# Where a GpSimd weight fill issues its next loads: after each of two subtractions, or both after the second

**Profile.** The page is one execution under the profiler, slowest core; times in us unless marked ns, Lnnn a source line. Parts: engine busy times, 40 slices in busy tenths (PEclk is TensorE's granted clock), DMA queues, the critical chain, the costliest instruction groups (busy, mean ns, idle before and its releaser), DMA issues.

```text
span 898.6 us, 16658 instructions
## 1 busy us (share of the span) xinstructions
PE 777.7 (87%) x4476; PEld 692.0 (77%) x4485; DVE 453.5 (50%) x916; ACT 293.8 (33%) x572; POOL 504.9 (56%) x361
## 2 busy tenths in 40 slices
PE   3565869887996879999999999998899999999991
PEld 3343557676675869999999999997799999889991
DVE  5877977897867763333334334333243333233331
ACT  1425536446451113233233233232133233132230
POOL 1734066074178761150687652685880487888882
PEclk9667979999999899999999999999899999999996
DMA  7439167179233543252456444454553358869999
GB/s 259 148 106 325 47 249 284 48 265 389 72 146 112 205 128 111 83 179 71 147 179 199 147 148 135 147 182 123 185 168 106 115 182 207 181 130 221 216 210 279
DMA packets 68858, 153.54 MB, mean 171 GB/s; under 512 B 6720, under 2 KB 8768, under 8 KB 68832
## 3 DMA queue, kind: packets, MB, share of 16 engines
q0 software_dynamic: 24400, 70.86, 30.2%
q1 hardware_dynamic: 32768, 59.03, 19.3%
q10 hardware_dynamic: 11664, 23.33, 7.1%
HBM read 85.43 MB, written 67.76 MB: 170 GB/s over the span
## 4 chain that ended last, share of the span: by engine, by line
PE 52%; POOL 18%; DVE 13%; issue 5%; DMA 4%; ACT 3%; ACTq 1%; POOLq 1%; SPq 0%; DVEq 0%
PE bank L600 27%; PE bank L617 14%; POOL acc L570 10%; POOL ring_lo L436 4%; PE bank L1013 3%; PE bank L608 2%; PE bank L625 2%; DMA wa<-in_ctx_dram 2%; POOL ring_hi L434 2%; DVE amax L1457 1%; PE bank L710 1%; ACTq L1163 1%; PE bank L728 1%; POOL ring_lo L446 1%; DVE xa L1450 1%
## 5 line engine op out<-in xcount | busy, mean ns | idle before, releaser
L600 PE MATMUL bank<-ring_hi,xr_hi 128*128 x632 | 163.1, 339 | 17.0 <-DVE xr_lo L1920 17.0
L600 PE MATMUL bank<-ring_hi,xr_lo 128*128 x632 | 155.7, 328 | 0.0
L600 PE MATMUL bank<-ring_lo,xr_hi 128*128 x632 | 155.4, 328 | 0.0
L434 POOL CAST ring_hi<-raw 128x1408 fp32r<-128x1408 f32 x34 | 47.0, 1381 | 162.5 <-PE bank L600 152.9
L600 PEld LDWEIGHTS bank<-ring_hi,xr_hi 128*128 128x128 f32 x632 | 110.7, 192 | 25.1 <-issue 18.9
L1069 ACT ACTIVATE ht_hi<-bank 128x384 fp32r<-128x384 f32 x95 | 46.6, 491 | 253.3 <-PE bank L608 253.3
L1929 DVE TENSOR_TENSOR ht_lo<-bank,ht_hi 128x384 fp32r<-128x384 f32 x79 | 44.1, 558 | 154.3 <-ACT ht_hi L1069 154.2
L617 PE MATMUL bank<-ring_hi,ht_hi 112*128 (+3 forms) x285 | 114.8, 403 | 3.6 <-DVE ht_lo L1929 1.3
L600 PEld LDWEIGHTS bank<-ring_hi,xr_lo 128*128 128x128 f32 x632 | 113.2, 191 | 0.0
L600 PEld LDWEIGHTS bank<-ring_lo,xr_hi 128*128 128x128 f32 x632 | 112.7, 191 | 0.0
L617 PE MATMUL bank<-ring_lo,ht_hi 112*128 (+3 forms) x285 | 112.6, 395 | 0.0
(11 more groups left out here) (181 smaller groups left out, 1274.6 us busy)
## 6 DMA issues: line engine op xcount, KB each, us to landing
raw<-in_L_ffn_w_routed_dram POOLq DMA_DIRECT2D x32, 704.0 KB, 4.9
x_in<-dispatched SPq DMA_DIRECT2D x79, 264.0 KB, 2.9
expert_out<-zero_rows ACTq DMA_DIRECT2D x9, 2304.0 KB, 19.6
expert_out<-y_out SPq DMA_DIRECT2D x79, 256.0 KB, 2.0
raw<-in_L_ffn_w_routed_dram POOLq DMA_DIRECT2D x16, 448.0 KB, 4.3
dispatched<-zero_rows SPq DMA_DIRECT2D x1, 4224.0 KB, 27.6
acc<-in_x_dram SPq DMA_DIRECT2D x4, 1024.0 KB, 11.4
wa<-in_fside_BxS2xS_dram SPq DMA_DIRECT2D x4, 1024.0 KB, 6.5
```

Source lines behind the costliest of these rows:

```text
L434: g.tensor_copy(hi, raw13[:, :, m, :]).then_inc(s[rounded], 1)
L600: last = mm(outs[m], half[:, c * P:(c + 1) * P], ring13(w, slot_at, c, m), start=(c == 0 and half is x_hi and w is ring13_hi), stop=(c == ...
```

**Timings so far.**

| | us |
|---|---|
| median of 3 runs | 904.07 (901.5 to 904.13) |
| the profiled execution, its own time | 900.27 |
| its span in the trace | 898.6 |
| PE busy | 777.7 (87% of the span) |
| PE weight loads busy | 692.0 (77%) |
| POOL busy | 504.9 (56%) |
| DVE busy | 453.5 (50%) |
| ACT busy | 293.8 (33%) |

**Computes.**

```python
x = x + tanh(g_xattn[0]) * xattn(layernorm(x), fside, ctx)
n = layernorm(x)
weights, indices = top_k(sigmoid(n @ gate_w.T) + gate_b, 4)
weights = weights / weights.sum(-1, keepdims=True)
shared = silu(n @ w1_shared) * (n @ w3_shared) @ w2_shared
h1, h2 = n @ w1_routed[e], n @ w3_routed[e]          # for every expert e
expert[e] = silu(h1 * h2) @ w2_routed[e]
x = x + tanh(g_ffn[0]) * (shared + sum of weight * expert over the 4 picked)
```

**Change tried.** The issue of the next expert's w1 load is taken out of the loop over w1 and w3. Both loads are now issued after the loop, once w3's subtraction has ended: w1's first, then w3's. The waits for each subtraction, and the instructions' number, stay.

```diff
                     pool.wait_ge(s[ready], n + 1)
                     wait_alone()
-                    load_next((1, 3)[m])
+                load_next(1)
+                load_next(3)
                 pool.wait_ge(s["raw2_in"], 32 * n + 32)
                 free2()
                 wait_alone()
```

**After the run.** The kernel now needs 0.65% less time.

| | before | after |
|---|---|---|
| median of 5 runs each, us | 904.13 (901.5 to 905.28) | 897.36 (895.2 to 898.44) |
| ratio | | 0.9935, 95% interval 0.9915 to 0.9956 |
| profiled execution, us | 900.27 (span 898.6) | 897.86 (span 896.1) |

The changed kernel is faster by 0.65%, within 0.44 and 0.85%.

What follows compares the result with a forecast made beforehand. PE bounds the kernel from 338 us except for stalls on w3's fill; from 708 POOL's savings come off the end. Tile stage 2.4 plus early fills 1.4 gave 3.8 us off 904.07, forecast 900.2 us; own range 898.4 to 902.0, whole 896.8 to 903.6.

Steps and rivals of the forecast that it cites:

- w3 earlier: In each fill, w3's cast follows w1's subtraction without a load between; w3 ready 1.24 us earlier (0.78 to 1.30).
- Both loads together: After w3's subtraction, two loads back to back precede w2's cast; each fill is 0.38 us shorter.
- The extra 1.1 us: A load starting 1.1 us later than usual after a subtraction; taken as 0, kept for the range.
- Transfers: w1's later load has 8.5 us to land against 5.3, cover 3.2 us; transfers cost nothing.
- The sum in the tile stage: Fills 11 to 16 and gathers: 1.62 + 0.76 = 2.4 us earlier; bounds 2.6, 0.6 and 0.9 us lost.
- Before the tiles: Fills 0 to 2: DVE waits end 0.65, 0.4 and 0.35 us earlier; 1.4 us, passed on whole to 623.
- 1, DVE shut out: Shared fill: the fourth L1450 waits for both loads and w2's cast, 2.45 us later; 903.3 us, chance 0.16.
- 2, the half-rate stretch: PE's 1.2 GHz stretch after the 4.03 us stall goes too, giving back 2.4 us; 897.8 us, chance 0.14.
- 3, nothing moves: w3's semaphore did not end the stalls; x_in or DVE is late next; 904.1 us, chance 0.10.
- 4, loads late: Fills 12 and 15 start 1.3 us later if w1's transfer takes 9.8 us; 902.8 us, chance 0.05.
- 5, held on POOL: Second load waits for the first to land, 4.1 us in each fill ahead of w2's cast; 912.6 us, chance 0.05.
- the prediction's own marks: Wrong if POOL idles before w1's cast, second load starts over 0.5 us late, or last gather under 3 us earlier.

Runs made afterwards that it cites:

- w3 later: The kernel after with one extra cast of w3 ahead of w3's own in fills 3 to 15; 902.19 us, ratio 1.0001 to the kernel before.
- four traces of after: The changed kernel, profiled in the result and in three unchanged repeats; ratios 0.9935, 0.9949, 0.9939 and 0.9941 to the kernel before.
- loads-last kernel: Loads of w1 and w3 moved on behind w2's subtraction in every fill; 898.16 us, ratio 0.9952 to the kernel before.
- tiles alone: The kernel before with both loads after w3's subtraction in fills 3 to 15 only; 898.88 us, ratio 0.9953.
- fill 0 alone: The kernel before with both loads behind w3's subtraction in fill 0 only; 902.3 us, ratio 1.0002.
- the kernel before, again: The kernel before, unchanged, run for a second trace and its spread; 902.65 us, ratio 0.9994, profiled execution 902.73.
- Early fills alone: The kernel before with both loads after w3's subtraction in fills 0 to 2 only; 899.35 us, ratio 0.9961.
- the third trace of after: The kernel after, unchanged, timed beside the mixed kernel; 898.44 us, ratio 0.9939 to the kernel before, this trace 898.94 us.
- second mixed trace: Repeat of the kernel after with w1's and w3's loads behind w2's subtraction in fills 1 and 2 alone; 895.09 us, ratio 0.9916 to the kernel before.

**Why the prediction was right.**

**w3 earlier.** 1.24 us forecast; the stretch from fill 11's first cast to the end of PE's first late stall is 1.3 shorter. The pause is 0.19 us in the loop's fills too, the lower of the two rows, not 0.25. The kernel with w3 later confirms that w3 is the cause: delay it by 1.3 us, loads left where they are, and the stretch is 12.39 again.

**Both loads together.** 0.38 us forecast, 0.46 measured: 0.06 from the pause, the rest from two loads that took 1.52 together. The extra 1.1 us that I kept for the range did not come on the path.

**Transfers.** Costed at nothing, and in fills 1 to 16 of the four traces of after no w1 cast waits for its load, though the median landing rose from 4.9 us to the 5.7 of this row of the page after, DMA issues:
```profile
raw<-in_L_ffn_w_routed_dram POOLq DMA_DIRECT2D x32, 704.0 KB, 5.7
```
One reading was wrong: the 0.68 us ahead of fill 13's w1 cast are no wait for PE, since all four traces of after have 0.67 or 0.68 there with no releaser (issue). From fill 12's w1 subtraction to that cast it is 17.86 us (653.95 - 636.09) and not 17.29; where nothing is waited for, it fell from 17.9 to 17.5 in fill 11, not from 17.7 to 17.3. A w1 load so has 8.7 us at the least (725.68 - 716.96 in fill 14), not 8.5: the slip made the cover look smaller than it was.

The Trainium skill (DMA: Bandwidth & Descriptors, Rules for kernel authors) says to issue early and wait late. In the fills of before and after the issue is early enough either way, and the rule does not decide. In the loads-last kernel it does, by the 2.2 to 2.7 us above, and there the trace agrees with it.

**The sum in the tile stage.** 2.4 us forecast. The four fill stretches gain 1.3 + 0.46 + 0.47 + 0.68 = 2.9 us; from fill 11's first cast to the span's end it is 283.9 and 283.5 in the two traces of before and 279.3 to 282.1 in the four of after, a mean of 280.7, 3.0 less. The undersized terms are the pause (0.06 in each of the four) and fill 15, where the pause ahead of the first gather, 1.46 us in the trace of before, is 1.20 as well. The runs of tiles alone, 4.2 us (2.9 to 5.6), have 2.9 at their lower end and 2.4 outside. (The term's lower bound, 0.6, is 0.5 by its own parts, 0.78 - 3 x 0.08.) The third stall was to be 3.6 us and is 3.26, from the same terms.

**Before the tiles.** 0.73, 0.4 and 0.4 us against 0.65, 0.4 and 0.35, with the mechanism as told inside each fill. That the stretch to 623 passes all of it on to the end is not shown: fill 0 alone has its 0.73 us in the trace and no gain in the time. The timeline of DVE in the kernel after:
```profile
35.98 8.26 DVE L1451 TENSOR_SCALAR xa<-acc,mean_var,rstd 128x512 f32<-128x512 f32 x4 [2.23 <-PE bank L711]
...
286.80 2.43 DVE L1600 TENSOR_TENSOR weight<-score,total 128x64 f32<-128x64 f32 x1
...
322.89 3.79 DVE L1953 TENSOR_TENSOR shifted<-onehot_all,row_base 128x1024 f32<-128x1024 f32 x1
...
328.23 3.07 DVE L1958 CAST out_row<-out_row_f 128x64 uint32<-128x64 f32 x1
```
and of POOL, w2's subtraction in fill 1 and w3's cast in fill 2:
```profile
285.44 3.70 POOL L447 TENSOR_TENSOR ring_lo<-raw,ring_hi 128x1536 fp32r<-128x1536 f32 x1
...
325.79 2.11 POOL L434 CAST ring_hi<-raw 128x1408 fp32r<-128x1408 f32 x1 [0.19 <-POOL ring_lo L436]
```
The cast that was to be held off by L1952 took 2.11 us instead of 1.36, and ended 1.2 us after L1953 did (326.68 + 1.22 = 327.90). In this trace the four L1451 spread over 8.26 us because the first began earlier; they end 10.19 after the fill's first cast, as in all four. The Trainium skill (SBUF — State Buffer, SBUF: two separate sides) says that VectorE and GpSimd share a pair of ports that one of them holds for a whole instruction while the other is blocked, where VectorE's operation runs in a two-port performance mode, or has two inputs in SBUF and GpSimd's reads SBUF. The two-input operations agree with it: L1600 ended 0.1 us after w2's subtraction (289.23 and 289.14), L1953 1.1 us after w1's (326.68 and 325.60), and the cast that followed had to wait for L1953. L1451 and L1958 have one such input and were held as well (L1958 to 331.30, w3's subtraction to 331.25); no run here shows in which mode they ran.

**Rivals.** 1, DVE shut out: no, the four operations ended 0.7 us earlier in every trace of after. 2, the half-rate stretch: not as told, but a part of it. In three of the four traces of after the granted clock in the stretch behind the first late stall rose from 0.72 to 1.00, PE idled longer at the second for it, as the prediction set against this rival, and yet the stretch behind that one was quicker too: 7.13 us up to L617 in the earlier trace rows, and 6.53, 6.52, 7.17 and 6.40 up to L618 in the four traces. Three of them gave back 0.6 to 0.7 of the 2.4 us. 3, nothing moves: no. 4, loads late: no. 5, held on POOL: of w1's and w3's loads one in each run, in fill 13, for 0.84 us and less than the 1.73 before it, and off the path, since POOL then waits 33 us for PE.

**What does not fit.** By the prediction's own marks the profiled pair spoke against it twice. In fill 13 the second load started 0.84 us after the first had ended, more than the half microsecond allowed; it cost nothing there. And the last gather started 2.4 us earlier and not 3. That was the profiled execution of before: in the kernel before, again, the last gather started at 884.44, with 1.3 us of the difference ahead of PE's second tile and 1.5 in the stretch of 283.56 against 282.10 behind it. Then the time fell by 5.3 us on the mean of four measurements (0.994), 1.5 more than the 3.8 forecast. Some 0.6 of that is the tile stage, as above. The other 0.9 has no place that is shown. Early fills alone measured 3.5 us (1.8 to 5.3), while the early stretches that I can name add up to 1.5. The traces point to fill 0: from its first cast to POOL's first scaling of the next linear's weights it is 30.68 to 31.71 us in the three traces of before, before again and tiles alone, and 28.27 to 30.02 in the nine that have fill 0 as in the kernel after. But the runs of fill 0 alone allow no more than 0.15%, 1.4 us, and the start of fill 11 changes from one execution to the next by more than the rest (613.87 to 615.68 in the four traces of after, 614.70 and 617.48 in two of before). It stays open. So the mechanism in the fills was right, and that 897.36 came out in the whole range was in part luck: its low end was there for rival 2, which gave back 0.6 to 0.7 us and not 2.4.

**What to carry to other kernels.**

On an engine that both computes and issues transfers, an issue between two computations costs the consumer of the second its own length and the pause in front of it (0.78 and 0.71 us here, less the 0.19 that stays); move it behind the last thing that somebody waits for, and issue neighbours together, as long as the time to landing still fits (8.7 us were enough here for a landing of 5 to 6; 2.8, in the loads-last kernel, were not). What stands ahead of a wait can differ by stage: in fills 1 and 2, where nobody needed the next weights soon, the loads did best behind w2's subtraction, an order that made POOL wait for them in the loop. Compare stretches between marks inside one trace, since the starts of rows drift by the clock of the stages ahead.

**What the runs showed of the hardware.**

- PE's granted clock differs between executions of the same program in the stretch behind a short stall: 1.00 and 0.67 in two of before (stalls of 3.21 and 2.15 us), 1.00 and 0.72 in two of after (both 2.58). Behind the first of these stalls it is worth 1.5 us: 282.1 us up to fill 11 in three traces, 283.5 to 283.7 in eleven. One profiled pair showed 2.4 us where the medians showed 6.8.
- How long PE idled did not tell how quick the next stretch was. Behind the second late stall five traces have 5.11 to 5.17 us of idling, then 0.72 to 0.74 and 6.40 to 6.53 us up to the next `project`; the third trace of after has 3.58, then 0.62 and 7.17. But loads last has 6.64, then 0.60 and 7.29, and the second mixed trace 3.77, then 0.76 and 6.34.
- A stall's own length says little: with w3 1.3 us later the second stall fell from 5.13 to 4.80 us, while PE resumed 1.26 us later after the first.
- Two loads issued by POOL one behind the other took 1.52 us and one pause of 0.71, in fill 13 a second pause of 0.84 between them; apart they had cost two pauses. A like pause, 1.81 us, stands between w2's two loads of fill 3 in every trace of before and after; its cause is not known here.
